# Local attention: queries and keys stored in DRAM by group of 512 tokens

## The chip, the cores and the metric

The kernel runs on one core of a Trainium2 chip. The metric is the device time of one execution in microseconds (us); the median of three runs of the kernel before is 2727.58 us (2727.57 to 2732.12). One further execution was recorded by the hardware profiler; that one took 2732.72 us, of which the trace spans 2730.9 us. A change of 0.2% is 5.5 us.

## What is computed

The program is a chain of four blocks on a tensor of 2 batches x 2048 tokens x 256 features (float32): windowed attention, a feed-forward with experts, causal attention with relative positions, and the feed-forward again, each with a layer norm ahead and a residual behind. The change touches only the first block:

```python
b, l, d = x.shape                      # 2, 2048, 256; 16 heads of 16 features
p = WINDOW // 2                        # 32
q = (x @ Wq.T).reshape(b, l, h, dh)
xp = jnp.pad(x, ((0, 0), (p, p), (0, 0)))
k = (xp @ Wk.T).reshape(b, l + 2 * p, h, dh)
v = (xp @ Wv.T).reshape(b, l + 2 * p, h, dh)
...
scores = jnp.einsum('blhd,blwhd->blhw', q, kw) * scale   # 64 keys around each query
attn = jax.nn.softmax(scores, axis=-1)
out = jnp.einsum('blhw,blwhd->blhd', attn, vw).reshape(b, l, d)
return out @ Wo.T + bo
```

So a query sees 64 keys: 32 on its left, itself and 31 on its right. Outside the sequence the padded tokens give keys and values of zero.

## The kernel before

Six stages follow one another, with a barrier of all engines between them: `pa` (projections for the windowed attention, to about 120 us), `wa` (windowed attention, 121 to 466 us), `fa` (feed-forward), `pb`, `ca` (causal attention, by far the longest) and `fb`. The two attention stages read what the projection stage before them left in DRAM.

**Stage pa** (`project_stage`, with `rel` false) goes through 8 groups of 512 tokens, four turns of two groups (k = 0, 1). For each group, PE transposes the normed input and computes four results of 128 features x 512 tokens: q = 0, 1 are the two halves of the queries, q = 2, 3 those of the keys. Each is split into three bf16 parts (high, middle, low) in `parts[:, k, q, 0:3, :]`: ACT writes the high part (`high`), DVE the rest, ACT the middle one, POOL the low one. SyncE (SP) waits for the low part and issues one DMA (L191) of the three parts into `qk_a`, a DRAM tensor `(2, 3, D, B, L + 2 * PAD)`: queries or keys, part, feature, batch, token with a margin of PAD = 32 columns at both ends. One partition's part is 512 bf16 = 1,024 bytes. After the four it waits for `v_out` and issues the store of the values (L200). It also issues the loads of the inputs ahead (L185). Before the turns it writes the margin columns of both ends of both batches with zeros (L171, four DMAs from the tile `edge`, each 12 x 128 pieces of 64 bytes) and the margins of the values (L174). SP's turns are emitted by `for_turns_ends`: the first and the last written out, a loop over those between. ACT's `high` waits until the parts buffer's last store (one turn earlier) has landed.

**Stage wa** (`window_stage`) holds the three parts stacked on partitions: tile `qs` has 96 partitions (six copies of 16 features: parts 0, 1, 2, 0, 1, 0) and tile `ks` the same with parts 2, 1, 0, 1, 0, 0, so that one bf16 matmul with 96 rows gives the product of the split operands. Each is two buffers (k = 0, 1) of 16 heads x 512 queries, or 16 heads x 576 keys (`KEYS = GROUP + WINDOW`). SP loads one group of queries by three DMAs (`STACK_RUNS`: 48, 32 and 16 partitions, L950), and one of keys by three (L960), then the inputs (L955) and the values (two DMAs, L968). The rows of a DMA are picked in DRAM by `stack_rows`:

```python
STACK_RUNS = ((0, 3, 0, 0), (3, 2, 0, 1), (5, 1, 0, 2))
...
    rows = qk[a, first, bass.ds(h, heads), batch, bass.ds(col, cols)]
    pitch = list(rows.ap[0])[0]
    return bass.AP(rows.tensor, rows.offset, [[H * pitch, copies * DH], [pitch, heads], [1, cols]])
```

The feature rows are ordered by feature within a head, then head, so one partition takes 16 neighbouring rows, one per head. In DRAM they lie `B * (L + 64)` elements = 8,448 bytes apart, so a partition's data are 16 pieces of 1,024 bytes (queries) or 1,152 bytes (keys). The first two groups are loaded at the stage's start in the order q, k, x, v of group 0 and then of group 1; later ones are issued at the third tile of each group, when the buffer's last scores are done, and between them SP stores the outputs (L996).

The compute runs in items of 4 heads x 128 queries, 16 per group, 128 in all: PE scores (L1134 mask, L1139), DVE maximum and subtraction (L1048, L1053), ACT exponential (L1090), PE transposes (L1150), ACT copy (L1097), PE product with the values (L1165), ACT copy (L1104), PE transpose back (L1175), DVE division (L1062, L1067); per tile PE turns and projects (L1182, L1191) and DVE adds the residual (L1078). PE's first scores wait for `q_loaded[0]` and `k_loaded[0]` (L1129, L1130). PE, DVE and ACT have their turns written out as SP has, with one loop for the turns between the first and the last.

Of the kernel before, what the change touches and what calls it, by code (L numbers as in the profile page):

```python
# [10 lines left out]
BF16 = mybir.dt.bfloat16  # L11
# [7 lines left out]
WINDOW = 64  # L19
PAD = WINDOW // 2  # L20
GROUP = 512
TILES = GROUP // P
MAX_REL = 256
LN_EPS = 1e-5
# [17 lines left out]
def stack_rows(qk, a, first, copies, h, heads, batch, col, cols):  # L42

    rows = qk[a, first, bass.ds(h, heads), batch, bass.ds(col, cols)]
    pitch = list(rows.ap[0])[0]
    return bass.AP(rows.tensor, rows.offset, [[H * pitch, copies * DH], [pitch, heads], [1, cols]])


class Stage:
# [55 lines left out]
def project_stage(nc, name, x, wq_t, wk_t, wv_t, qk, v, pek0=None, pev0=None):  # L105
# [5 lines left out]
    rel = pek0 is not None  # L111
    off = 0 if rel else PAD
    turns = NTOK // GROUP // 2
    with Stage(nc, name) as s:
        ident, zeroed, ident_ready = s.sb("ident", [P, P]), s.sem("zeroed"), s.sem("ident_ready")
        w = s.sb("w", [P, 3, CK, D])
# [26 lines left out]
            for n in ("qk_done", "high_done", "rest_done", "mid_done", "low_done", "parts_stored"))  # L143
        v_done, v_out, v_stored = (s.sems(n, 2) for n in ("v_done", "v_out", "v_stored"))
        edges_stored = s.sem("edges_stored")
        edge, edges_set = s.sb("edge", [P, 2 * 3 * CK, PAD], BF16), s.sem("edges_set")
        vedge = s.sb("vedge", [PAD, H, DH + 1])

        passed = s.sem("passed")
# [3 lines left out]
        @block.sync  # L153
        def _(sp):
            sp.dma_start(xg[:, 0, :, :], xv[0, 0, :, :, :]).then_inc(x_loaded[0], 16)
            for n, src in enumerate((wq_t, wk_t, wv_t)):
                sp.dma_start(w[:, n, :, :], src.rearrange("(k p) f -> p k f", p=P)).then_inc(w_loaded, 16)
            if rel:
                for ck in range(CK):
                    sp.dma_start(kbias[:, 1 + ck:2 + ck],  # L160
                                 bass.AP(pek0.tensor, pek0.offset + ck * (P // H), [[1, P // H], [0, H], [1, 1]]))\
                        .then_inc(bias_loaded, 16)
                sp.dma_start(vbias[:, :], bass.AP(pev0.tensor, pev0.offset, [[0, P], [1, DH]])).then_inc(bias_loaded, 16)
            sp.dma_start(xg[:, 1, :, :], xv[0, 1, :, :, :]).then_inc(x_loaded[1], 16)
            if not rel:

                sp.wait_ge(edges_set, 3)
                for bb in range(B):
                    for c0 in (0, PAD + L):
                        rows = qk[0, 0, 0:P, bb, c0:c0 + PAD]  # L170
                        sp.dma_start(bass.AP(rows.tensor, rows.offset,  # L171
                                             [list(rows.ap[0]), [P * rows.ap[0][0], 2 * 3 * CK], [1, PAD]]),
                                     edge[:, :, :]).then_inc(edges_stored, 16)
                        sp.dma_start(v[bb, c0:c0 + PAD, :], vedge[:, :, :].rearrange("p h d -> p (h d)")).then_inc(edges_stored, 16)  # L174

            def turn(t, first, last):
                done, ahead = sp.snap(t + 1), sp.snap(t + 1)
                col = sp.snap((t % 2) * (2 * GROUP) + off)
                batch = sp.snap(t // 2)
                tile = sp.snap((t % 2) * (2 * TILES))  # L180
                for k in range(2):
                    if not last:

                        sp.wait_ge(normed[k], done)
                        sp.dma_start(xg[:, k, :, :], xv[ahead, k, :, :, :]).then_inc(x_loaded[k], 16)  # L185
                    for q in range(4):
                        a, ck = q // 2, q % 2
                        sp.wait_ge(low_done[k][q], done)
                        sp.sem_inc(passed, 1)
                        dst = qk[a, :, ck * P:(ck + 1) * P, batch, bass.ds(col + k * GROUP, GROUP)]  # L190
                        sp.dma_start(dst.rearrange("a f c -> f a c"), parts[:, k, q, :, :])\  # L191
                            .then_inc(parts_stored[k][q], 16)
                    sp.wait_ge(v_out[k], done)
                    sp.sem_inc(passed, 1)
                    if rel:
                        dst = v[batch, :, :, bass.ds(tile + k * TILES, TILES), :]
                        sp.dma_start(dst.rearrange("h p i d -> p h i d"), vout[:, k, :, :, :]).then_inc(v_stored[k], 16)
                    else:
                        dst = v[batch, bass.ds(col + k * GROUP, GROUP), :]
                        sp.dma_start(dst.rearrange("(i p) c -> p i c", p=P),  # L200
                                     vout[:, k, :, :, :].rearrange("p i h d -> p i (h d)")).then_inc(v_stored[k], 16)

            for_turns_ends(sp, turns, turn)
            for k in range(2):
                for q in range(4):
                    sp.wait_ge(parts_stored[k][q], 16 * turns)
                sp.wait_ge(v_stored[k], 16 * turns)
            if not rel:
                sp.wait_ge(edges_stored, 16 * B * 2 * 2)
# [114 lines left out]
        def _(act):  # L324
# [8 lines left out]
            def high(t, k, q, first):  # L333
                act.wait_ge(qk_done[k][q], t + 1)
                if not first:
                    act.wait_ge(parts_stored[k][q], t * 16)
                column = max(0, q - 1)
                nc.scalar.activation(parts[:, k, q, stored_at(q // 2, 0), :], ps_qk[:, q, :], ACT.Identity,
                                     bias=kbias[:, column:column + 1], scale=SCORE_SCALE if q < 2 else 1.0)\
                    .then_inc(high_done[k][q], 1)  # L340
# [509 lines left out]
def window_stage(nc, name, x, out, qk, v, wo_t, bo):  # L850
# [16 lines left out]
    with Stage(nc, name) as s:  # L867
# [68 lines left out]
        def u_batch(u):  # L936
            return u // 2

        def u_col(u):
            return (u % 2) * (2 * GROUP)  # L940

        @block.sync
        def _(sp):
            sp.dma_start(wo_sb[:, :, :], wo_t.rearrange("(k p) f -> p k f", p=P)).then_inc(w_loaded, 16)
            sp.dma_start(bo_sb[:, :], bass.AP(bo.tensor, bo.offset, [[0, P], [1, D]])).then_inc(w_loaded, 16)

            def load_q(k, u):
                batch, col = u_batch(u), u_col(u)
                for n, copies, left, right in STACK_RUNS:
                    sp.dma_start(qs[n * DH:(n + copies) * DH, k, :, :],  # L950
                                 stack_rows(qk, 0, left, copies, 0, H, batch, col + (PAD + k * GROUP), GROUP))\
                        .then_inc(q_loaded[k], 16)

            def load_x(k, u):
                sp.dma_start(xg[:, k, :, :], xv[u, k, :, :, :]).then_inc(x_loaded[k], 16)  # L955

            def load_k(k, u):
                batch, col = u_batch(u), u_col(u)
                for n, copies, left, right in STACK_RUNS:
                    sp.dma_start(ks[n * DH:(n + copies) * DH, k, :, :],  # L960
                                 stack_rows(qk, 1, right, copies, 0, H, batch, col + k * GROUP, KEYS))\
                        .then_inc(k_loaded[k], 16)

            def load_v(k, u):
# [961 lines left out]
def hybrid_layer_kernel(nc, a, out):  # L1926
# [3 lines left out]

    x0 = a["x"].rearrange("b l c -> (b l) c")
    x1, x2 = (scratch(f"x{n}", (NTOK, D)) for n in (1, 2))
    qk_a = scratch("qk_a", (2, 3, D, B, L + 2 * PAD), BF16)
    v_a = scratch("v_a", (B, L + 2 * PAD, H * (DH + 1)))
    qk_b = scratch("qk_b", (2, 3, D, B, L), BF16)
    v_b = scratch("v_b", (B, H, P, L // P, DH + 1))
# [37 lines left out]
```

## Time and profile before

| what | us |
|---|---|
| median of three runs | 2727.58 |
| the profiled execution | 2732.72 |
| its span in the trace | 2730.9 |
| stage pa, first instruction to the last store's issue | 0 to 117 |
| stage wa, first instruction to the last output | 121 to 466 |

Times in the trace are counted from the start of the span. "PEclk" is the TensorE clock granted, as a share of full speed. "DMA" is the mean busy share of the core's 16 DMA engines (overlapping transfers can bring it over 1), GB/s what they moved. In the rows "SPq" is SP issuing a DMA: its duration is how long the issue took, not the transfer. "<-" after an idle time names what ended it; "issue" means that the profile shows nothing that the engine waited for.

### The profile page before, as it was taken

The numbers are of one execution on the slowest core, as the hardware profiler recorded it, in microseconds if no ns is written. First come the engines' busy times: TensorE is split into PE (matmuls) and PEld (weight loads), VectorE is DVE, ScalarE is ACT, GpSimd is POOL, SyncE is SP. The second block draws the span as 40 slices with busy tenths as digits, with TensorE's granted clock in tenths as the row PEclk, the third lists the DMA queues.
The fourth block names the chain that finished last, engine by engine and source line by source line (L and its number), as shares of the span: only waits on it lengthen the run. The fifth ranks groups of instructions, "written<-read, shape, count | busy, mean of one in ns | idle before, by whom it ended". The sixth has DMA issues, their size and how long they took to land. (4 is left out here: it accounts for less than half of the span.)

```text
span 2730.9 us, 55840 instructions
## 1 busy us (share of the span) xinstructions
PE 2425.3 (89%) x17253; PEld 1421.4 (52%) x17316; DVE 1752.3 (64%) x5647; ACT 1561.4 (57%) x3230; POOL 106.0 (4%) x110
## 2 busy tenths in 40 slices
PE   7678787999968499999999999999999999799998
PEld 4345454666645254444544444444444454457666
DVE  6467576222237388888888888888888887522221
ACT  3346465332324277777777777777777776433332
POOL 2300000000013000000000000000000000000000
PEclk9889898999989699999999999999999999899999
DMA  5697782411027699988988898888888898531100
GB/s 176 190 174 140 135 143 66 117 47 46 17 86 201 181 269 278 260 266 249 267 251 259 257 275 260 257 257 258 265 260 261 257 268 238 161 98 39 46 16 16
DMA packets 472944, 498.74 MB, mean 183 GB/s; under 512 B 115973, under 2 KB 432825, under 8 KB 472761
## 3 DMA queue, kind: packets, MB, share of 16 engines
q1 hardware_dynamic: 472760, 496.64, 66.1%
q8 instruction: 74, 1.21, 0.2%
q14 instruction: 110, 0.89, 0.1%
HBM read 276.27 MB, written 220.21 MB: 182 GB/s over the span
## 5 line engine op out<-in xcount | busy, mean ns | idle before, releaser
L1620 DVE TENSOR_REDUCE ca_top<-ca_ps 128x1 f32<-128x512 f32 (+3 forms) x896 | 501.5, 584 | 43.6 <-PE ca_ps L1801 36.5
L1736 ACT ACTIVATE ca_pt<-ca_ps 128x512 f32<-128x512 f32 (+3 forms) x896 | 430.2, 527 | 85.8 <-PE ca_ps L1832 75.9
L1801 PE MATMUL ca_ps<-ca_ks,ca_qs 96*128 96x512 bf16 (+3 forms) x1408 | 416.3, 339 | 40.9 <-DVE ca_top L1636 23.0
L1881 PE MATMUL ca_ps_o<-ca_pt,ca_vh 128*17 128x512 f32 (+3 forms) x2560 | 391.4, 547 | 1.9 <-issue 0.9
L1747 ACT ACTIVATE ca_p<-ca_p,ca_negtop 128x384 f32<-128x384 f32 (+2 forms) x512 | 309.8, 605 | 30.7 <-DVE ca_negtop L1641 29.9
L1832 PE MATMUL ca_ps<-ca_qs,ca_ks 99*128 99x512 bf16 (+3 forms) x896 | 268.0, 347 | 22.7 <-DVE ca_pt L1414 19.3
L1636 DVE CUSTOM_DVE_ANT_0 ca_p<-ca_ps,ca_bias 128x384 f32<-128x384 f32 (+2 forms) x512 | 270.6, 529 | 22.5 <-issue 22.1
L1810 PE MATMUL ca_ps<-ca_ident,ca_p 128*128 128x128 f32 x1440 | 250.5, 280 | 21.1 <-ACT ca_p L1747 11.4
L1708 ACT ACTIVATE ca_r_sb<-ca_ps 128x512 f32<-128x512 f32 x256 | 152.9, 599 | 117.0 <-PE ca_ps L1777 115.1
L1801 PEld LDWEIGHTS ca_ps<-ca_ks,ca_qs 96*128 96x128 bf16 x1408 | 133.4, 98 | 163.1 <-DVE ca_top L1636 42.0
L1708 ACT ACTIVATE ca_wt<-ca_ps 128x512 f32<-128x512 f32 x192 | 115.6, 602 | 155.4 <-PE ca_ps L1788 153.2
L1810 PEld LDWEIGHTS ca_ps<-ca_ident,ca_p 128*128 128x128 f32 x1440 | 173.5, 144 | 46.6 <-issue 26.0
L1414 DVE COPY ca_pt<-ca_ps 128x384 f32<-128x384 f32 (+2 forms) x256 | 129.3, 505 | 90.1 <-PE ca_ps L1810 49.5
L1788 PEld LDWEIGHTS ca_ps<-ca_ident,ca_w 128*128 128x128 f32 x1024 | 110.7, 141 | 130.6 <-issue 116.8
L1881 PEld LDWEIGHTS ca_ps_o<-ca_pt,ca_vh 128*17 128x17 f32 x2560 | 97.0, 96 | 150.7 <-issue 104.1
L1788 PE MATMUL ca_ps<-ca_ident,ca_w 128*128 128x128 f32 x1024 | 167.3, 286 | 4.3 <-DMA ca_w<-prob_rows 3.0
L1881 PE MATMUL ca_ps_o<-ca_wt,ca_pev_d 128*17 128x512 f32 x512 | 137.3, 600 | 0.0
L1097 ACT ACTIVATE wa_pt<-wa_ps_p 128x512 f32<-128x512 f32 x128 | 76.5, 597 | 98.9 <-PE wa_ps_p L1150 98.8
L1708 ACT ACTIVATE ca_pt<-ca_ps 128x384 f32<-128x384 f32 x256 | 128.2, 501 | 3.3 <-PE ca_ps L1810 3.0
L1048 DVE TENSOR_REDUCE wa_top<-wa_ps_s 128x4 f32<-128x512 f32 x128 | 88.6, 692 | 53.9 <-PE wa_ps_s L1139 50.2
L1832 PEld LDWEIGHTS ca_ps<-ca_qs,ca_ks 99*128 99x128 bf16 x896 | 84.5, 100 | 66.6 <-DVE ca_pt L1414 22.9
L770 PE MATMUL fb_ps_h<-fb_xt,fb_sw 128*128 128x512 f32 x256 | 115.3, 600 | 0.9 <-DVE fb_xt L605 0.9
(212 smaller groups left out, 3768.9 us busy)
## 6 DMA issues: line engine op xcount, KB each, us to landing
ca_bias<-bias_rows SPq DMA_DIRECT2D x256, 384.0 KB, 4.4
prob_rows<-ca_p SPq DMA_DIRECT2D x256, 384.0 KB, 4.5
bias_rows<-ca_r_sb SPq DMA_DIRECT2D x256, 256.0 KB, 4.4
ca_w<-prob_rows SPq DMA_DIRECT2D x256, 256.0 KB, 4.0
qk_a<-pa_parts SPq DMA_DIRECT2D x32, 384.0 KB, 2.6
qk_b<-pb_parts SPq DMA_DIRECT2D x32, 384.0 KB, 2.7
wa_vh<-v_a SPq DMA_DIRECT2D x16, 544.0 KB, 14.1
wa_ks<-qk_a SPq DMA_DIRECT2D x8, 864.0 KB, 17.5
```

The lines of the kernel that those rows point to most:

```text
L770: last = nc.tensor.matmul(ps_h[:, 2 * (c % 2) + n, :], w[:, ck, c * P:(c + 1) * P], xt[:, k, ck, :], start=ck == 0, stop=ck == CK - 1)
L1414: copy(pt[:, b0:b0 + blocks, (i % 4) * P:(i % 4 + 1) * P], ps[:, bank, 0:blocks * P].rearrange("p (b q) -> p b q", q=P))\
L1620: nc.vector.tensor_reduce(top[:, m % 2, c:c + 1], ps[:, bank, 0:far[c][1]], AX.X, ALU.max)\
L1636: nc.vector.tensor_tensor_reduce(out=p[:, sl, NEAR - keys:NEAR], in0=ps[:, bank, 0:keys], in1=bias[:, sl, NEAR - keys:NEAR], scale=1.0, sc ...
L1708: return nc.scalar.activation(out, in_, ACT.Copy)
L1736: nc.scalar.activation(pt[:, PT_AT[g % GPH] + b, q0:GROUP], ps[:, bank, q0:GROUP], ACT.Exp)\
L1747: nc.scalar.activation(row, row, ACT.Exp, bias=negtop[:, sl:sl + 1]).then_inc(expd[sl], 1)
L1788: last = nc.tensor.transpose(ps[:, bank, u * MAX_REL + c * P:u * MAX_REL + (c + 1) * P], w[:, j % PAIR_SLOTS, u, c * P:(c + 1) * P], ident ...
L1801: nc.tensor.matmul(ps[:, bank, 0:keys], qs[0:STACK, k, i * P:(i + 1) * P], ks[0:STACK, k, k0:k0 + keys], start=True, stop=True).then_inc(b ...
L1810: last = nc.tensor.transpose(ps[:, bank, b * P:(b + 1) * P], p[:, m % SLOTS, (3 - blocks + b) * P:(4 - blocks + b) * P], ident[:, :])
L1832: nc.tensor.matmul(ps[:, bank, q0:GROUP], ks[:, k, b * P:(b + 1) * P], qs[:, k, gi * GROUP + q0:(gi + 1) * GROUP], start=True, stop=True). ...
L1881: done = nc.tensor.matmul(ps_o[strip * CT:strip * CT + DV, q0:GROUP], left, right[:, q0:GROUP], start=strip not in strips[:n], stop=strip ...
```

## The change

Two DRAM tensors replace `qk_a`: `q_a` with shape (8 groups, 3 parts, 256 features, 512) and `k_a` with shape (12 groups, 3, 256, 576). A key group holds its 512 columns and 32 margin columns on either side; the last four entries of `k_a` (two for each batch) take what lies outside the sequence and are read by nobody. In stage pa:

- the stores of the queries stay one DMA of 384 pieces of 1,024 bytes;
- the stores of the keys (q = 2, 3 of each group) become three DMAs: the 512 columns, the first 32 columns once more into the margin behind the group before, and the last 32 into the margin ahead of the group behind, 384 pieces of 64 bytes each. That is 4 more DMAs for each group, 32 in all;
- the zero margins are 2 DMAs for each batch as before, of half the pieces (768 of 64 bytes), as the queries have none;
- SP's four turns are written out in full; ACT waits for 48 instead of 16 on the keys' buffers.

In stage wa the DMAs are as many as before, to the same partitions with the same bytes, but what a partition reads (16 heads x 512 or 576 columns) is one contiguous run of DRAM: 16,384 or 18,432 bytes, and it is contiguous in its partition of the tile too. Stages pb and ca keep their form. The diff:

```diff
--- before.py
+++ after.py
@@ -19,6 +19,7 @@
 WINDOW = 64
 PAD = WINDOW // 2
 GROUP = 512
+GROUPS_ROW = L // GROUP
 TILES = GROUP // P
 MAX_REL = 256
 LN_EPS = 1e-5
@@ -46,6 +47,13 @@
     return bass.AP(rows.tensor, rows.offset, [[H * pitch, copies * DH], [pitch, heads], [1, cols]])
 
 
+def group_rows(parts, group, first, copies):
+
+    rows = parts[group, first, 0, :]
+    cols = parts.shape[-1]
+    return bass.AP(rows.tensor, rows.offset, [[H * cols, copies * DH], [cols, H], [1, cols]])
+
+
 class Stage:
 
 
@@ -111,6 +119,7 @@
     rel = pek0 is not None
     off = 0 if rel else PAD
     turns = NTOK // GROUP // 2
+    STORED = (16, 16, 16, 16) if rel else (16, 16, 48, 48)
     with Stage(nc, name) as s:
         ident, zeroed, ident_ready = s.sb("ident", [P, P]), s.sem("zeroed"), s.sem("ident_ready")
         w = s.sb("w", [P, 3, CK, D])
@@ -143,7 +152,7 @@
             for n in ("qk_done", "high_done", "rest_done", "mid_done", "low_done", "parts_stored"))
         v_done, v_out, v_stored = (s.sems(n, 2) for n in ("v_done", "v_out", "v_stored"))
         edges_stored = s.sem("edges_stored")
-        edge, edges_set = s.sb("edge", [P, 2 * 3 * CK, PAD], BF16), s.sem("edges_set")
+        edge, edges_set = s.sb("edge", [P, 3 * CK, PAD], BF16), s.sem("edges_set")
         vedge = s.sb("vedge", [PAD, H, DH + 1])
 
         passed = s.sem("passed")
@@ -166,18 +175,33 @@
 
                 sp.wait_ge(edges_set, 3)
                 for bb in range(B):
+                    for u, c0 in ((bb * GROUPS_ROW, 0), ((bb + 1) * GROUPS_ROW - 1, PAD + GROUP)):
+                        rows = qk[1][u, 0, 0:P, c0:c0 + PAD]
+                        pitch = list(rows.ap[0])[0]
+                        sp.dma_start(bass.AP(rows.tensor, rows.offset, [[pitch, P], [P * pitch, 3 * CK], [1, PAD]]),
+                                     edge[:, :, :]).then_inc(edges_stored, 16)
                     for c0 in (0, PAD + L):
-                        rows = qk[0, 0, 0:P, bb, c0:c0 + PAD]
-                        sp.dma_start(bass.AP(rows.tensor, rows.offset,
-                                             [list(rows.ap[0]), [P * rows.ap[0][0], 2 * 3 * CK], [1, PAD]]),
-                                     edge[:, :, :]).then_inc(edges_stored, 16)
                         sp.dma_start(v[bb, c0:c0 + PAD, :], vedge[:, :, :].rearrange("p h d -> p (h d)")).then_inc(edges_stored, 16)
 
+            def store_parts(t, k, q):
+
+                a, ck = q // 2, q % 2
+                u, features = 2 * t + k, slice(ck * P, (ck + 1) * P)
+                if a == 0:
+                    sp.dma_start(qk[0][u, :, features, :].rearrange("a f c -> f a c"), parts[:, k, q, :, :])\
+                        .then_inc(parts_stored[k][q], 16)
+                    return
+                outside = [qk[1][NTOK // GROUP + 2 * (u // GROUPS_ROW) + n, :, features, 0:PAD] for n in range(2)]
+                before = qk[1][u - 1, :, features, PAD + GROUP:GROUP + WINDOW] if u % GROUPS_ROW else outside[0]
+                behind = qk[1][u + 1, :, features, 0:PAD] if (u + 1) % GROUPS_ROW else outside[1]
+                for to, c0, cols in ((qk[1][u, :, features, PAD:PAD + GROUP], 0, GROUP), (before, 0, PAD), (behind, GROUP - PAD, PAD)):
+                    sp.dma_start(to.rearrange("a f c -> f a c"), parts[:, k, q, :, c0:c0 + cols])\
+                        .then_inc(parts_stored[k][q], 16)
+
             def turn(t, first, last):
-                done, ahead = sp.snap(t + 1), sp.snap(t + 1)
-                col = sp.snap((t % 2) * (2 * GROUP) + off)
-                batch = sp.snap(t // 2)
-                tile = sp.snap((t % 2) * (2 * TILES))
+                done, ahead, batch, tile, col = t + 1, t + 1, t // 2, (t % 2) * (2 * TILES), (t % 2) * (2 * GROUP) + off
+                if rel:
+                    done, ahead, batch, tile, col = (sp.snap(x) for x in (done, ahead, batch, tile, col))
                 for k in range(2):
                     if not last:
 
@@ -187,6 +211,9 @@
                         a, ck = q // 2, q % 2
                         sp.wait_ge(low_done[k][q], done)
                         sp.sem_inc(passed, 1)
+                        if not rel:
+                            store_parts(t, k, q)
+                            continue
                         dst = qk[a, :, ck * P:(ck + 1) * P, batch, bass.ds(col + k * GROUP, GROUP)]
                         sp.dma_start(dst.rearrange("a f c -> f a c"), parts[:, k, q, :, :])\
                             .then_inc(parts_stored[k][q], 16)
@@ -200,10 +227,14 @@
                         sp.dma_start(dst.rearrange("(i p) c -> p i c", p=P),
                                      vout[:, k, :, :, :].rearrange("p i h d -> p i (h d)")).then_inc(v_stored[k], 16)
 
-            for_turns_ends(sp, turns, turn)
+            if rel:
+                for_turns_ends(sp, turns, turn)
+            else:
+                for t in range(turns):
+                    turn(t, t == 0, t == turns - 1)
             for k in range(2):
                 for q in range(4):
-                    sp.wait_ge(parts_stored[k][q], 16 * turns)
+                    sp.wait_ge(parts_stored[k][q], STORED[q] * turns)
                 sp.wait_ge(v_stored[k], 16 * turns)
             if not rel:
                 sp.wait_ge(edges_stored, 16 * B * 2 * 2)
@@ -333,7 +364,7 @@
             def high(t, k, q, first):
                 act.wait_ge(qk_done[k][q], t + 1)
                 if not first:
-                    act.wait_ge(parts_stored[k][q], t * 16)
+                    act.wait_ge(parts_stored[k][q], t * STORED[q])
                 column = max(0, q - 1)
                 nc.scalar.activation(parts[:, k, q, stored_at(q // 2, 0), :], ps_qk[:, q, :], ACT.Identity,
                                      bias=kbias[:, column:column + 1], scale=SCORE_SCALE if q < 2 else 1.0)\
@@ -939,26 +970,27 @@
         def u_col(u):
             return (u % 2) * (2 * GROUP)
 
+        def group_of(u, k):
+            return u * 2 + k
+
         @block.sync
         def _(sp):
             sp.dma_start(wo_sb[:, :, :], wo_t.rearrange("(k p) f -> p k f", p=P)).then_inc(w_loaded, 16)
             sp.dma_start(bo_sb[:, :], bass.AP(bo.tensor, bo.offset, [[0, P], [1, D]])).then_inc(w_loaded, 16)
 
             def load_q(k, u):
-                batch, col = u_batch(u), u_col(u)
                 for n, copies, left, right in STACK_RUNS:
                     sp.dma_start(qs[n * DH:(n + copies) * DH, k, :, :],
-                                 stack_rows(qk, 0, left, copies, 0, H, batch, col + (PAD + k * GROUP), GROUP))\
+                                 group_rows(qk[0], group_of(u, k), left, copies))\
                         .then_inc(q_loaded[k], 16)
 
             def load_x(k, u):
                 sp.dma_start(xg[:, k, :, :], xv[u, k, :, :, :]).then_inc(x_loaded[k], 16)
 
             def load_k(k, u):
-                batch, col = u_batch(u), u_col(u)
                 for n, copies, left, right in STACK_RUNS:
                     sp.dma_start(ks[n * DH:(n + copies) * DH, k, :, :],
-                                 stack_rows(qk, 1, right, copies, 0, H, batch, col + k * GROUP, KEYS))\
+                                 group_rows(qk[1], group_of(u, k), right, copies))\
                         .then_inc(k_loaded[k], 16)
 
             def load_v(k, u):
@@ -1930,7 +1962,8 @@
 
     x0 = a["x"].rearrange("b l c -> (b l) c")
     x1, x2 = (scratch(f"x{n}", (NTOK, D)) for n in (1, 2))
-    qk_a = scratch("qk_a", (2, 3, D, B, L + 2 * PAD), BF16)
+    qk_a = (scratch("q_a", (NTOK // GROUP, 3, D, GROUP), BF16),
+            scratch("k_a", (NTOK // GROUP + 2 * B, 3, D, GROUP + WINDOW), BF16))
     v_a = scratch("v_a", (B, L + 2 * PAD, H * (DH + 1)))
     qk_b = scratch("qk_b", (2, 3, D, B, L), BF16)
     v_b = scratch("v_b", (B, H, P, L // P, DH + 1))
```

## Rows read from the trace of the kernel before

**Rows 1.** The page: busy times, and PE's busy tenths in 40 slices.
```profile
PE 2425.3 (89%) x17253; PEld 1421.4 (52%) x17316; DVE 1752.3 (64%) x5647; ACT 1561.4 (57%) x3230; POOL 106.0 (4%) x110
...
PE   7678787999968499999999999999999999799998
```

**Rows 2.** Waits from 147 to 467 us (engine, line, waited for: total us, times, longest).
```profile
PE wa_ps_s L1139 <- DMA wa_ks<-qk_a: 32.2, 1, 32.2
...
PE wa_ps_o L1165 <- issue: 12.5, 6, 4.5
PE wa_ps_p L1150 <- issue: 11.4, 2, 8.2
PE wa_ps_s L1139 <- issue: 10.5, 9, 7.4
...
PE wa_ps_y L1191 <- issue: 4.0, 1, 4.0
```

**Rows 3.** Timeline of SP as stage wa starts (start us, duration us).
```profile
124.44 7.13 SPq L960 DMA_DIRECT2D wa_ks<-qk_a  x3
...
132.85 7.89 SPq L968 DMA_DIRECT2D wa_vh<-v_a  x2
```

**Rows 4.** DMA issues from 121 to 465 us: count, KB each, median us to landing.
```profile
wa_ks<-qk_a SPq DMA_DIRECT2D x8, 864.0 KB, 17.5
wa_qs<-qk_a SPq DMA_DIRECT2D x8, 768.0 KB, 8.6
```

**Rows 5.** Windows: length, busy time per engine, PEclk, DMA share, GB/s.
```profile
124.00:146.00 22.00, 0.00 (x0) 0.00 (x0) 0.00 (x0) 0.00 (x0) 1.87 (x3) 0.50 1.08 160
126.00:130.00 4.00, 0.00 (x0) 0.00 (x0) 0.00 (x0) 0.00 (x0) 0.16 (x1) 0.50 1.09 142
131.00:133.00 2.00, 0.00 (x0) 0.00 (x0) 0.00 (x0) 0.00 (x0) 0.00 (x0) 0.50 1.13 216
136.00:140.00 4.00, 0.00 (x0) 0.00 (x0) 0.00 (x0) 0.00 (x0) 0.00 (x0) 0.50 1.10 137
142.00:144.00 2.00, 0.00 (x0) 0.00 (x0) 0.00 (x0) 0.00 (x0) 0.00 (x0) 0.50 1.10 222
144.00:146.00 2.00, 0.00 (x0) 0.00 (x0) 0.00 (x0) 0.00 (x0) 0.00 (x0) 0.50 1.13 120
148.00:150.00 2.00, 1.59 (x14) 0.60 (x10) 1.78 (x3) 0.36 (x1) 1.58 (x1) 0.50 1.12 370
911.00:914.00 3.00, 0.59 (x2) 0.12 (x2) 2.18 (x7) 0.00 (x0) 0.00 (x0) 0.50 0.96 197
```

**Rows 6.** Timeline of PE in stage wa: its first start and its longest idle times after it.
```profile
147.51 0.64 PE L1139 MATMUL wa_ps_s<-wa_ks,wa_qs 96*64 96x128 bf16 x8 [32.24 <-DMA wa_ks<-qk_a]
...
306.26 0.64 PE L1139 MATMUL wa_ps_s<-wa_ks,wa_qs 96*64 96x128 bf16 x8 [7.36 <-issue]
315.70 0.58 PE L1150 MATMUL wa_ps_p<-wa_ident,wa_pr 128*128 128x128 f32 x2 [8.19 <-issue]
```

**Rows 7.** Windows: the stage's compute, and one of its load stretches.
```profile
147.00:467.00 320.00, 267.58 (x3969) 175.54 (x4032) 231.97 (x544) 187.20 (x416) 18.86 (x8) 0.92 0.68 128
300.00:324.00 24.00, 9.41 (x121) 6.27 (x125) 6.29 (x14) 4.59 (x11) 0.00 (x0) 0.64 1.07 166
```

**Rows 8.** DMA from 121 to 465 us: packets of the queue named instruction.
```profile
q8 instruction: 36, 0.59, 0.8%
```

**Rows 9.** Timeline of SP as stage pa ends.
```profile
114.38 1.49 SPq L191 DMA_DIRECT2D qk_a<-pa_parts  x2
...
116.81 0.37 SPq L200 DMA_DIRECT2D v_a<-pa_vout  x1
```

**Rows 10.** Timeline of SP as stage pa starts: the zero margins.
```profile
3.31 0.51 SPq L171 DMA_DIRECT2D qk_a<-pa_edge  x1
...
10.38 0.43 SPq L171 DMA_DIRECT2D qk_a<-pa_edge  x1
...
11.64 0.42 SPq L185 DMA_DIRECT2D pa_xg<-in_x  x1
```

## The prediction

> **What bounds the kernel now.** I read the page first: PE is busy for 89% of the span, but the slices show that most of this lies in the causal attention, and the busy shares of the whole say nothing of the stage that changes [rows 1]. The change touches only what stage pa stores and stage wa loads, so the next views are the waits, the timelines and the windows of these two stages. In stage wa there is one wait for a transfer of the changed kind: PE's first scores wait 32.2 us for the key load [rows 2]; they start at 147.51 us [rows 6], so 26 us of it lie in the stage itself, which begins at 121. After that no engine waits for a later load of queries or keys; these are issued a group ahead. From 147 to 467 us DVE is the busiest engine after PE, with 232 of 320 us [rows 7]; it does 128 items. The rest of the time is lost mostly in another way: PE stands idle with "issue" as the only reason, in four groups of rows that sum to 12.5 + 11.4 + 10.5 + 4.0 = 38.4 us [rows 2]. Nine of these gaps are over 1 us, 35.1 us together (two of them, 7.36 and 8.19 us, make up 15.6 [rows 6]), and all nine lie in stretches in which loads are running. In the same stretches the queue "instruction" moves 36 packets of 16 KB (0.59 MB over 36) [rows 8]. I take these gaps for PE's next instructions being fetched behind the data; that is an inference, as the profile names no releaser.
>
> So two things in stage wa can pay: the first load, fully exposed, and the length of the load stretches, through PE's gaps.
>
> **What limits the loads.** The load of one group of queries and keys is 3.34 MB: the DMAs of 48 partitions are 768 and 864 KB [rows 4], and those of 32 and 16 partitions add two thirds and one third, so twice 1,632 KB. From 124 to 146 us the DMA engines are full (share 1.08) but move only 160 GB/s [rows 5]. The loads of the values, with pieces of 1,088 bytes into 128 partitions, reach 370 GB/s two microseconds later [rows 5]. If the size of the piece were the cause, values and keys would go alike. What differs is the destination, and the three DMAs of each stack show it: 142 GB/s while 48 partitions are written, 216 with 32; then for the keys 137, 222, and 120 with 16 partitions [rows 5]. The pieces of the three are the same, only the partitions differ, and keys repeat what queries did. Most of the slowness is therefore in the destination, which the change leaves as it is.
>
> The Trainium skill has a rule for this, in "SBUF — State Buffer", Door 1: The DMA port swizzle: the bandwidth follows from how many of the 16 ports the partitions reach, 8 partitions to a port. By it partitions 0 to 47 reach 8 ports, and two thirds of the bytes go to four of them; at the page's 435 GB/s over 16 ports I estimate 163 GB/s for the first DMA, 218 for the second and 109 for the third, 20.5 us for a group. The trace's 142, 216 and 120 agree with the order and nearly with the size. By that rule alone the gain at the start would be nearly nothing.
>
> Something is left for the piece. Stage ca loads the same stack shape (48, 32 and 16 partitions) from the other tensor with pieces of a whole row of 2,048 columns, 4,096 bytes. Its first six DMAs run from 911 to 914 us at 197 GB/s [rows 5]. Against the 160 that is a fifth faster for pieces four times as long. The new pieces are 16 and 18 KB, longer than anything that the trace shows on this queue.
>
> **The change, part by part.**
>
> Start of stage wa: 3.34 MB at 160 GB/s take 20.9 us, at 197 they take 17.0 us: a gain of 3.9 us. Bounds: none (the destination sets all), and the rate of the values, 370 GB/s: 9.0 us, a gain of 11.9. I take the middle row, because it alone has the same partitions.
>
> Later loads: seven more groups, whose q and k shorten by the same 3.9 us each in a stretch of about 30 us (q, k, x and v), 13%. No one waits for them, so the only effect is on PE's gaps: 13% of 35.1 us is 4.6 us. Bounds: 0, and with the load at 370 GB/s a stretch of 18 us, 40% of 35.1: 14.0 us. What a long piece does to a fetch may have the other sign and is a rival below. SP's issues get shorter too (the three of ks block SP for 7.13 us, those of the values for 7.89, because the descriptors find no room [rows 3]); SP is not on the path then, so this is costed at nothing. Its cover is the issuing a group ahead.
>
> Key stores in stage pa: 4 more DMAs per group on SP. A DMA with 1,536 pieces of 64 bytes took 0.43 us to issue [rows 10], so I take 0.43 us for each of the new ones with 384 pieces: four are 1.7 us a group, where the stage takes 117/8 = 14.6 us a group and SP mostly waits. Queued behind them on SP are the store of the values and the load of the inputs two groups ahead. In the last group: the stores of q2 and q3 are issued from 114.38 to 115.87 us and the values' at 116.81, when v_out comes [rows 9]. Two margins fit between the first two (0.75 us free against 0.86), two behind (0.86 of 0.94): values' store 0 to 0.1 us later. The pieces themselves: four DMAs of 1,536 were moved in at most 3.31 to 11.64 us [rows 10], 1.36 ns a piece, so 768 behind q3 hold the last store by at most 1.0 us. ACT's wait for the parts buffer comes a turn (25 us) later and hides the rest. The barrier at 121 us waits for the landings, so this part is exposed: 0 to 1.1 us, I take 0.5. Should the cover be gone (each DMA 1 us instead of 0.43), 2.3 us a group would show at v's store, some 2 us at the end.
>
> Zero margins, half the pieces: SP and DMA get up to 4 us of room before 11.6 us [rows 10], where only the next inputs wait, needed much later: nothing. SP's unrolled turns and the other address arithmetic: a few instructions of an engine that waits: nothing. The query stores are unchanged in pieces: nothing.
>
> Sum: -3.9 - 4.6 + 0.5 = -8.0 us. On the profiled execution's 2732.7 that gives 2724.7 us; it lay 5.1 us above the median, and the difference applies alike: 2727.6 - 8.0 = 2719.6 us.
>
> **The rivals.**
>
> A, large gain: the gathering of short pieces from rows 8,448 bytes apart is the cause, and one run per partition goes at the values' rate. -11.9 - 14.0 + 0.5 = -25.4: 2702 us. For it: the engines are busy at 1.08 and would be so with slow reads as well. Against it: the three rates by partitions, and 197 GB/s with pieces four times as long. PE's gaps could also shrink by themselves, if a fetch queues behind a number of descriptors instead of bytes; that ends here as well.
>
> B, no change: the destination sets all, or the run of 16 KB is not used as one piece (the access pattern still names 16 rows of 512). Then 2727.6 + 0.5 = 2728 us. For it: 137 GB/s for pieces of 1,152 bytes beside 142 for 1,024, so a longer piece gains nothing there.
>
> C, slower: long pieces hold up PE's instruction blocks. If a block on its DMA engine must wait for the piece in front, that piece takes, at 142/16 = 8.9 GB/s for an engine, 1,024/8.9 = 0.12 us now and 16,384/8.9 = 1.8 us after. With one such wait in each of the nine gaps: +16.6 us; -3.9 + 0.5 + 16.6 = +13.2: 2741 us. Two thirds of the 36 blocks fall in load stretches, and if each delay were a gap it would be 24 x 1.8 = 43 us. It decides from 0.4 us a gap on (9 x 0.4 = the 3.4 us of the start and the stores). For it: the gaps of 7.36 and 8.19 us are within a load and show that a fetch can wait very long. Against it: in these waits many short pieces passed, so bytes in front may count either way. The Trainium skill, in "DMA: Bandwidth & Descriptors", Queues, rings and completion order, has an engine switch between queues only after a whole packet; no row here tells how many pieces a packet holds.
>
> A slower granted clock goes with the gaps: 0.64 of full from 300 to 324 us, behind the longest two [rows 7], so it follows whichever of these holds.
>
> **How the numbers follow.** A change of this kernel is measured from about 0.2%, 5.5 us. Chances: the forecast's case (-3 to -15 us) 0.40, of which 0.07 lies within 5.5 us; A 0.16; B 0.21; C 0.23. Faster 0.33 + 0.16 = 0.49, same 0.07 + 0.21 = 0.28, slower 0.23. The range goes from 2698, a little below A, to 2746, a little above C's first price. The forecast's own range is 2712 to 2725.
>
> **What the profile after would show.** The packets of the page fall if the runs are one piece (24 loads of queries and of keys now make 24,576 packets of 1 to 1.2 KB). The load at the start: windows near 200 GB/s, PE's first scores at 143.6 us plus 0.5 instead of 147.5. If the three DMAs still show three different rates, the destination is confirmed; all near 370 would be A; unchanged, B. PE's "issue" rows sum to about 34 us; above 50 is C, below 25 A. SP's row for ks is far below 7.13 us. The start of stage wa moves from 121 us by less than 1.1 us. The prediction is wrong if the loads' rate does not move, or if PE's gaps move by more than the loads do.

## The result and the profile after

The changed kernel takes 2750.7 us at the median of eight runs (2738.96 to 2760.81), the kernel before beside it 2732.4 us (eight runs, 2727.57 to 2740.01). The ratio is 1.0066 with an interval of 1.0041 to 1.0090: slower by 0.66%, where 0.3% faster was forecast and 2746 us was the upper end of the range. The profiled execution of the changed kernel took 2746.5 us, with a span of 2744.7 against 2730.9.

From the page of the changed kernel:

```profile
DMA packets 459631, 499.33 MB, mean 182 GB/s; under 512 B 125700, under 2 KB 417976, under 8 KB 457912
```

1,719 packets are now of 8 KB or more: the runs of 16,384 and 18,432 bytes are moved as one piece each (96 x 2 x 8 = 1,536 of them; the other 183 were there before). The change does what it says.

The timeline of SP where stage pa ends and wa starts; it answers to [rows 9] and [rows 3]:

```profile
109.78 2.09 SPq L191 DMA_DIRECT2D q_a<-pa_parts  x2
113.22 3.42 SPq L198 DMA_DIRECT2D k_a<-pa_parts  x6
116.75 0.45 SPq L227 DMA_DIRECT2D v_a<-pa_vout  x1
121.34 0.38 SPq L978 DMA_DIRECT2D wa_wo<-in_a_wo_t  x1
...
122.28 1.35 SPq L983 DMA_DIRECT2D wa_qs<-q_a  x3
123.67 2.30 SPq L992 DMA_DIRECT2D wa_ks<-k_a  x3
```

The margins cost nothing at the stage's end: the values' store is issued at 116.75 us (116.81 before) and the next stage starts at 121.34. SP issues the key loads in 2.30 us instead of 7.13.

The windows of the first load, and of the stage from the first scores to its end, in the changed kernel (they answer to [rows 5] and [rows 7]; the last three columns are PEclk, DMA share and GB/s):

```profile
126.00:130.00 4.00, 0.00 (x0) 0.00 (x0) 0.00 (x0) 0.00 (x0) 0.14 (x1) 0.50 0.97 201
131.00:133.00 2.00, 0.00 (x0) 0.00 (x0) 0.00 (x0) 0.00 (x0) 0.00 (x0) 0.50 0.93 223
136.00:140.00 4.00, 0.00 (x0) 0.00 (x0) 0.00 (x0) 0.00 (x0) 0.00 (x0) 0.50 0.93 209
...
143.40:479.00 335.60, 285.93 (x4032) 179.88 (x4032) 232.41 (x544) 187.33 (x416) 18.83 (x8) 0.88 0.60 122
```

And PE's waits in that stage, and its two longest idle times, which answer to [rows 2] and [rows 6]:

```profile
PE wa_ps_s L1166 <- DMA wa_ks<-k_a: 29.2, 1, 29.2
PE wa_ps_p L1182 <- issue: 13.4, 2, 10.4
PE wa_ps_o L1197 <- issue: 13.3, 5, 3.3
PE wa_ps_s L1166 <- issue: 10.8, 1, 10.8
PE wa_ps_s L1171 <- issue: 6.8, 2, 4.2
```

```profile
313.63 0.60 PE L1166 MATMUL wa_ps_s<-wa_mask,wa_identb 128*128 128x512 bf16 x1 [10.81 <-issue]
325.79 0.58 PE L1182 MATMUL wa_ps_p<-wa_ident,wa_pr 128*128 128x128 f32 x2 [10.37 <-issue]
```

Where the 13.8 us of the span are: the first scores start at 143.35 us instead of 147.51 (-4.2; the trace of before lacks the record of the mask product ahead of it, and the first product of queries and keys starts 3.6 us earlier, at 143.87); from there to the next stage's first load it is 335.7 us instead of 320.3 (+15.4); the rest of the program is 2265.7 instead of 2263.1 us (+2.6; it varied by up to 20 us between the profiles of kernels that leave it alone, so this can't be told from nothing). Within the 15.4, PE's gaps put down to issue grow from 38.4 to 44.3 us (+5.9), 5.6 us of it in the two longest (21.2 us together instead of 15.6). What is left, 9.5 us, goes with the clock. Its mean in the stage falls from 0.92 to 0.88. As it has two levels, 1.2 and 2.4 GHz, a mean of 0.92 is 16% of 320 us, 51 us, at the lower one, and 0.88 is 24% of 336 us, 81 us. 30 us more at the lower level stand beside the 9.5 us.

These are single profiles, and the stage scatters. Second profiles had 324.6 us, 40.1 us of gaps and a mean clock of 0.91 for the kernel before, 335.6 us, 48.1 us and 0.89 for the changed one. What holds over the profiles of all kernels below, but for the one with limited loads, is that the stage's time outside the gaps goes with its mean clock: 270 us at 0.98, 274 at 0.95, 282 to 289 from 0.92 to 0.90, and 287 to 293 from 0.89 to 0.87.

### The profile page after: what moved, and what is told of

Its sections match the earlier page's. It is cut to its first block and busy times, and to the rows that moved or that the text cites. A ratio compares the mean times of both kernels' runs of the same rounds, so it can differ in the third digit from the quotient of the medians.

```text
span 2744.7 us, 55878 instructions
## 1 busy us (share of the span) xinstructions
PE 2440.4 (89%) x17316; PEld 1425.8 (52%) x17316; DVE 1753.6 (64%) x5647; ACT 1560.2 (57%) x3230; POOL 105.7 (4%) x110
## 5 line engine op out<-in xcount | busy, mean ns | idle before, releaser
L1652 DVE TENSOR_REDUCE ca_top<-ca_ps 128x1 f32<-128x512 f32 (+3 forms) x896 | 501.3, 583 | 46.1 <-PE ca_ps L1833 39.7
L1668 DVE CUSTOM_DVE_ANT_0 ca_p<-ca_ps,ca_bias 128x384 f32<-128x384 f32 (+2 forms) x512 | 270.3, 528 | 23.3 <-issue 22.9
L1842 PE MATMUL ca_ps<-ca_ident,ca_p 128*128 128x128 f32 x1440 | 249.9, 279 | 21.2 <-ACT ca_p L1779 11.8
```

The costliest lines, as they stand in the source:

```text
L1652: nc.vector.tensor_reduce(top[:, m % 2, c:c + 1], ps[:, bank, 0:far[c][1]], AX.X, ALU.max)\
L1668: nc.vector.tensor_tensor_reduce(out=p[:, sl, NEAR - keys:NEAR], in0=ps[:, bank, 0:keys], in1=bias[:, sl, NEAR - keys:NEAR], scale=1.0, sc ...
L1842: last = nc.tensor.transpose(ps[:, bank, b * P:(b + 1) * P], p[:, m % SLOTS, (3 - blocks + b) * P:(4 - blocks + b) * P], ident[:, :])
```

## The experiments

Each kernel is compared with runs of the kernel before on the same chip. Twelve runs of a kernel scatter by some 5 us, so a ratio is known to about 0.15%; the last two kernels had six and five runs. The intervals in brackets are of 95%.

**The change again, and pieces cut short.** The tiles `qs` and `ks` got spare bytes behind each head or each fourth, so that the runs break while DRAM and stores stay; the third kernel keeps the long pieces and limits what is queued.

```diff
-        qs = s.sb("qs", [STACK, 2, H, GROUP], BF16)
+        qs = s.sb("qs", [STACK, 2, H // PIECE_HEADS, PIECE_HEADS * GROUP + 32], BF16)
...
-                    sp.dma_start(qs[n * DH:(n + copies) * DH, k, :, :],
+                    sp.dma_start(qs[n * DH:(n + copies) * DH, k, :, 0:PIECE_HEADS * GROUP],
```

```diff
                         load_q(k, ahead)
+                        sp.wait_ge(q_loaded[k], all_runs)
                         load_k(k, ahead)
+                        sp.wait_ge(k_loaded[k], all_runs)
```

> The changed kernel once more, beside the others on one chip. PE's gaps put down to issue in stage wa sum to 44 us in its first profile, against 38 before. Each theory expects 0.4 to 1.0% above the kernel before; this run only sets the base for the three beside it.

> The DRAM tensors by group and the stores stay as changed; the tiles qs and ks get 64 spare bytes behind each head, so that each load falls into pieces of 1,024 and 1,152 bytes again. Theory 1 (long pieces hold up PE's instruction blocks): the time falls back to that of the kernel before within 0.2%, PE's issue gaps to 38 us, the first scores start at 147 us again. Theory 2 (the layout in DRAM or the 64-byte stores are the cause): the time stays 0.4 to 1.0% above the kernel before, with gaps near 44 us. Theory 3 (SP no longer blocks while it issues, so more bytes of load queue ahead of a fetch): SP blocks again for 7 us in the key loads, and the time falls as by theory 1; the run with limited loads tells these two apart.

> The same with 64 spare bytes behind every fourth head: pieces of 4,096 and 4,608 bytes. Theory 1: a piece holds a fetch for a quarter of the time, so gaps near 40 us, while most of the gain at the start stays (the rows of stage ca showed 197 GB/s for 4,096 bytes): 0 to 4 us below the kernel before. Theory 2: 0.4 to 1.0% above before. Theory 3: as the changed kernel, since so few pieces still leave SP unblocked: 0.4 to 1.0% above.

> The changed kernel with its long pieces, but SP waits for the queries' load to land before it issues the keys', and for the keys' before it issues x and v, so less is queued at one time. Theory 1: the gaps stay at 44 us or more (pieces as long as ever), time 0.4 to 1.2% above before. Theory 2: the same. Theory 3: gaps at or under 38 us, and but for some 2 us per wait at the stage's start the time of the kernel before.

Measured against before: the change again 1.0053 (1.0036 to 1.0070); pieces of 1 KB 1.0038 (1.0022 to 1.0055); of 4 KB 1.0060 (1.0040 to 1.0081); limited 1.0063 (1.0035 to 1.0091). PE's issue gaps summed to 48.1, 39.7, 47.2 and 41.4 us, the two longest were 8.3 and 9.7; 6.84 and 8.45; 8.9 and 9.5; 5.9 and 8.1 us. Limiting the queue shortened the gaps by 6.7 us but cost as much in waiting: the first scores came 28.9 us after the stage's first DMA instead of 25.8, and PE waited 3.7 us for the values. Short pieces bring the gaps back to those before, yet most of the loss stays; the intervals of 1.0053 and 1.0038 overlap, so the price of the long piece is not told from nothing by the time alone. The two longest gaps tell a part of it. With pieces of 1 KB and three loads for a stack they sum to 15.3 to 16.3 us in all eight profiles of kernels that keep PE's branch, whatever the layout in DRAM; with pieces of 4 or 16 KB for queries and keys to 17.4 to 21.2 us in four; with the loads limited to 14.0. So long pieces queued together do lengthen these two, by 1 to 6 us. With 1 KB pieces, by group:

```profile
313.23 0.64 PE L1173 MATMUL wa_ps_s<-wa_ks,wa_qs 96*64 96x128 bf16 x8 [6.84 <-issue]
...
322.94 0.59 PE L1184 MATMUL wa_ps_p<-wa_ident,wa_pr 128*128 128x128 f32 x2 [8.45 <-issue]
```

A gain of 4 KB pieces, which I had expected from stage ca, is not there. The windows of the first load with 4 KB pieces:

```profile
128.00:131.00 3.00, 0.00 (x0) 0.00 (x0) 0.00 (x0) 0.00 (x0) 0.00 (x0) 0.50 1.02 153
...
136.00:141.00 5.00, 0.00 (x0) 0.00 (x0) 0.00 (x0) 0.00 (x0) 0.00 (x0) 0.50 1.01 135
142.00:144.00 2.00, 0.00 (x0) 0.00 (x0) 0.00 (x0) 0.00 (x0) 0.00 (x0) 0.50 1.06 217
```

They are near those of 1 KB pieces [rows 5]. With all pieces of 16 KB and more, the first scores came 22.0, 25.8, 26.3 and 23.3 us after the stage's first DMA in four profiles; in six of the layout before it took 25.3 to 26.5 us. The long piece brings 0 to 4 us here, 1.4 on average.

**What PE's gaps are.** PE's four turns of stage wa written out, in both kernels; the kernel before once more; and queries alone by group.

```diff
-            for_turns_ends(engine, turns, turn)
+            if engine is nc.tensor:
+                for t in range(turns):
+                    turn(t, t == 0, t == turns - 1)
+            else:
+                for_turns_ends(engine, turns, turn)
```

```diff
-    qk_a = scratch("qk_a", (2, 3, D, B, L + 2 * PAD), BF16)
+    qk_a = (scratch("q_a", (NTOK // GROUP, 3, D, GROUP), BF16),
+            scratch("k_a", (3, D, B, L + 2 * PAD), BF16))
```

> The kernel before once more, for a profile on the same chip as its rivals: time within 0.1% of the runs of before. If stage wa's gaps (35 us over 1 us) and its length of 320 us repeat, the eight to fifteen us that the changed kernel and the two with short pieces have more in this stage are real; if they scatter by 8 us, only the medians of the times can be used.

> The kernel before with PE's four turns of stage wa written out, so that PE never branches back there. If the idle times put down to issue are instructions being fetched behind the loads, the two longest ones (7.36 and 8.19 us, at the branch back at 299 us) shrink to 2 to 5 us like those without a branch: 8 to 12 us faster (0.3 to 0.4%). If they were something else of the stage, no change.

> The changed kernel with PE's turns of stage wa written out. Its two longest gaps (10.81 and 10.37 us) should go to 3 to 5 us: 12 to 15 us faster than the changed kernel. If the loss against before lies in these two gaps, it ends within 0.15% of the kernel before with PE written out; if it lies in every load stretch, it stays 0.3 to 0.4% behind that one.

> The kernel before with the queries alone stored by group (runs of 16,384 bytes for the query loads); the keys, their zero margins, SP's loop and the number of stores stay as before. Theory 1 (pieces of 16 KB hold up PE's blocks): some 0.3% slower than before, half of the change's loss, gaps over 38 us. Theory 2 (the keys' part is the cause: margins written from neighbours and the pitch of 1,152 bytes): no change within 0.1%. Theory 4 (reading any tensor laid out by group is what costs, whatever the piece): 0.2 to 0.4% slower.

Measured: before again 0.9996 (0.9980 to 1.0012); before with PE written out 0.9968 (0.9950 to 0.9986), 7.8 us less at the median; the change with PE written out 0.9984 (0.9967 to 1.0001); queries only 1.0018 (1.0002 to 1.0034), below the 0.3% that theory 1 had and at the low end of theory 4. Where the branch back had cost 7.12 and 8.18 us on this chip, one gap is left in the same stretch:

```profile
318.57 0.41 PE L1169 MATMUL wa_ps_o<-wa_pt,wa_vh 128*17 128x64 f32 x5 [4.59 <-issue]
```

So the two longest gaps belong to the branch back during a load. That PE's next instructions arrive late there fits this; the profile names no releaser. Of the change's 0.5 to 0.7% some 0.16% is left between the two kernels with PE written out, with intervals that overlap, so much of the loss seems to be at that branch. By the two ratios the changed kernel gained some 19 us from it, more than the 12 to 15 expected; but it ran on another chip.

**Rows, padding, margins, SP's turns.** The changed kernel with its rows 8,448 bytes apart again; and parts done alone.

```diff
-    qk_a = (scratch("q_a", (NTOK // GROUP, 3, D, GROUP), BF16),
-            scratch("k_a", (NTOK // GROUP + 2 * B, 3, D, GROUP + WINDOW), BF16))
+    qk_a = (scratch("q_a", (NTOK // GROUP, 3, D, B * (L + 2 * PAD)), BF16),
+            scratch("k_a", (NTOK // GROUP + 2 * B, 3, D, B * (L + 2 * PAD)), BF16))
```

> The changed kernel, its tensors by group and all its stores, but each row of q_a and k_a is 8,448 bytes apart from the next as in the kernel before, so the pieces are 1,024 and 1,152 bytes again and lie as far apart as ever. The tiles are not padded. Theory A (what costs is reading rows packed close in DRAM, as in the run with short pieces of packed rows, 0.38% over before): back to before within 0.15%. Theory B (the 32 more DMAs of margins, SP's written-out turns): 0.3 to 0.5% over before, as with the packed rows.

> The kernel before with nothing changed but 64 spare bytes behind each head in the tiles qs and ks. It tests whether the padding itself costs the 0.38% of the run with pieces of 1 KB. Theories A and B expect no change within 0.15%; if it is 0.2% or more slower, the padding is to blame there and packed rows with short pieces cost little.

> The kernel before with only SP's four turns of stage pa written out. It has 38 instructions more or fewer of an engine that mostly waits. If the written-out turns carry the rest, 0.3% slower than before; every other theory expects no change within 0.15%.

> The kernel before with the 32 margin DMAs of the changed kernel added behind the keys' stores, of the same size (384 pieces of 64 bytes), into a DRAM tensor that nobody reads. If the margin stores carry the rest, 0.3% slower, and stage pa or wa shows where; otherwise no change within 0.15%, since stage pa ended at the same time with them as without.

> The changed kernel without the 32 margin DMAs in its turns: all margins are instead filled with zeros before the first turn, so keys at the edges of groups are missing from the result. If these DMAs carry the rest, it is 0.3% faster than the changed kernel, 0.2 to 0.3% over before; if the loads do, it stays 0.5 to 0.6% over before.

> Only the queries by group, but with 64 spare bytes behind each head in the tile, so that their loads fall into pieces of 1,024 bytes. With pieces of 16 KB the same kernel was 0.18% slower than before. If the long piece is what costs there, no change against before within 0.15%; if the layout by group is, 0.2 to 0.3% slower.

The edits of the last four: in the kernel before, SP's `for t in range(turns)` as in the change; two further stores behind each of the keys' into a tensor of their own; in the changed kernel the loop over `before` and `behind` taken out and `edge` stored to all groups ahead, so that the result lacks the keys next to a group; and queries by group with the padded tile.

Measured: wide rows 1.0029 (1.0015 to 1.0044); padding 1.0007 (0.9989 to 1.0026); SP written out 1.0007 (0.9991 to 1.0023); margins added 1.0008 (0.9995 to 1.0021); the change without the margin stores 1.0055 (1.0036 to 1.0073); queries by group in short pieces 1.0025 (1.0009 to 1.0040). None of padding, SP's turns and margins costs what can be measured alone; that small costs of the three add up is not excluded (the upper bounds are 0.26, 0.23 and 0.21%). Every kernel that keeps PE's branch and whose loads read tensors by group is slower, with short pieces and long, packed rows and wide: 0.2% with the queries alone, 0.3 to 0.4% with both and short pieces, 0.5 to 0.7% with both and longer ones. The wide rows contradict the expectation that packed rows are what costs. Their profile has 42.8 us of gaps, and this window:

```profile
147.40:478.50 331.10, 273.56 (x3969) 178.97 (x4031) 232.11 (x544) 187.55 (x416) 18.86 (x8) 0.89 0.65 123
```

Neither explains the loss. The padded kernel, no slower than before, had 43.4 us of gaps, and the one with added margin stores, no slower at the median, had 332.2 us from the first scores at a mean clock of 0.87 (its profiled execution took 2747.3 us, its median is 2736.9). With short pieces by group the gaps were 39.7 to 42.8 us, in kernels as fast as before 37.9 to 43.4. So the profiles do not show where these 0.2 to 0.4% are spent, and why a by-group tensor with short pieces costs them is not settled. Its first address in a row and the place of the other tensors in DRAM both move with it, and neither was tried alone.

**What sets the loads' rate.** The kernel before, with six parts in DRAM instead of three and one load of 96 partitions for the queries and one for the keys of a group; then with PE written out as well.

```diff
-                        dst = qk[a, :, ck * P:(ck + 1) * P, batch, bass.ds(col + k * GROUP, GROUP)]
-                        sp.dma_start(dst.rearrange("a f c -> f a c"), parts[:, k, q, :, :])\
+                        for n, copies, left, right in STACK_RUNS:
+                            at = right if a else left
+                            dst = qk[a, n:n + copies, ck * P:(ck + 1) * P, batch, bass.ds(col + k * GROUP, GROUP)]
+                            sp.dma_start(dst.rearrange("a f c -> f a c"), parts[:, k, q, at:at + copies, :])\
...
-                for n, copies, left, right in STACK_RUNS:
-                    sp.dma_start(qs[n * DH:(n + copies) * DH, k, :, :],
+                sp.dma_start(qs[:, k, :, :],
```

> The kernel before, with six stacked parts instead of three in DRAM (three stores for each of one, twice the bytes stored by stage pa) so that queries and keys of a group load by one DMA each into all 96 partitions; pieces stay at 1,024 and 1,152 bytes. If the partitions that a DMA writes set its rate (142 GB/s with 48, 216 with 32, 120 with 16), 96 partitions load at 280 to 330 GB/s: 10 to 12 us for a group instead of 21, first scores 8 to 10 us earlier, PE's gaps 38 -> 25 to 30 us; stage pa ends 1 to 3 us later; time 0.4 to 0.7% below before. If the gathering of short pieces sets it, the rate stays near 160 and the time rises by stage pa's part.

> The same with PE's turns of stage wa written out. The two effects should add but for the gaps they share: 0.7 to 0.9% below the kernel before. If the partitions do not set the rate, 0.2 to 0.3% below, as by the written-out turns alone.

Measured: 2705.1 us, 0.9893 (0.9867 to 0.9920), and 2695.4 us, 0.9847 (0.9825 to 0.9869). Pieces are as short as ever, and still the first load runs at 223 GB/s; from the first scores the stage takes 296 and 278 us instead of 320. Windows of the first of the two, then the stage of the second and PE's waits in it:

```profile
129.00:146.00 17.00, 0.00 (x0) 0.00 (x0) 0.00 (x0) 0.00 (x0) 1.26 (x2) 0.50 1.08 223
147.30:443.10 295.80, 259.66 (x3969) 171.13 (x4031) 231.17 (x544) 187.24 (x416) 18.85 (x8) 0.95 0.58 137
```

```profile
146.70:424.60 277.90, 255.78 (x3969) 169.04 (x4031) 230.92 (x544) 187.09 (x416) 18.86 (x8) 0.98 0.61 146
```

```profile
PE wa_ps_o L1176 <- issue: 4.2, 5, 1.9
PE wa_ps_s L1150 <- issue: 2.1, 2, 1.4
PE wa_ps_p L1161 <- issue: 1.3, 1, 1.3
```

The rate fell short of the 280 to 330 that I expected; 223 is no more than the 209 to 234 GB/s that loads into 32 partitions reached, so for 96 something else limits, and no run shows what. The edit also makes one DMA of three and reads six stored copies where three parts were read, the high one three times over; these were not tried apart. Stage pa ends some 4 to 5 us later instead of 1 to 3 (wa starts at 125.70 us instead of 121.35), and little is gained at the start; the gain is in PE's gaps, 21.9 us and then 7.6 instead of 38 to 40, and in the clock, 0.95 and 0.98. Both kernels are faster than before and after; the second is the best of this study, by 1.5%. The gains, 1.1 and 1.5%, are larger than the 0.4 to 0.7 and 0.7 to 0.9% expected.

## Why the prediction was wrong

**What bounds the stage**: right. The views named the first load and PE's gaps, and writing PE's turns out shows that the two longest belong to the branch back. That they are late instructions stays the inference that fits.

**What limits the loads**: right in part. With pieces of 1 and 4 KB the rate follows the partitions written. With 16 KB the second profile of the change shows the same order (158, 234 and 160 GB/s), the first nearly none (201, 223 and 209). One load of 96 partitions ran at 223 GB/s, so the partitions are not the only limit. The rule on SBUF's ports in the Trainium skill, "SBUF — State Buffer", Door 1: The DMA port swizzle, gives the order of the three rates with short pieces, and was the better guide for the first term than the row of stage ca that I took. The 201 and 209 GB/s lie above the 163 that I had estimated from its figure for 48 partitions; there the measurement decides.

**Start of stage wa, -3.9 us**: -4.2 in the first profile, 1.4 us on average over four profiles with long pieces, so too large by more than half, and the agreement of the first profile was luck. The 197 GB/s from stage ca did not carry over.

**Later loads, -4.6 us**: this is the step that failed, in sign. I scaled PE's gaps with the length of the load stretches; they grew from 38 to 40 us to 44 to 48 us, though SP was free sooner. And I gave the clock no price of its own: the first pair of profiles has 5.9 us more of gaps and 9.5 us more outside them, at a lower mean clock, the second pair 8.0 and 3.0 us. The layout in DRAM itself was put at nothing too, and with short pieces it went with a loss of 0.2 to 0.4% whose cause is open.

**Key stores, +0.5 us**: nothing to be seen at the stage's end; the added stores alone give 1.0008, which can't be told from none or from 0.5 us. **Margins at the start, SP's turns**: nothing that can be measured.

**Rivals**: A is refuted, no change of pieces gave a large gain. B was nearly right of the loads' rate, but not of the time. C ended on the right side and near the size (2741 us forecast; the difference is 18 us where it said 13), and its mark, gaps above 50 us, was not reached. Its mechanism shows at the branch back, where long pieces made the two longest gaps 1 to 6 us longer, not in all nine gaps as it had it. It is at most a part: cut pieces brought the gaps back to 39.7 us, but the time stayed 0.38% above before. The rest hangs on the by-group tensors and is open.

## What to carry to other kernels

Read the rates of transfers that differ only in their partitions before you blame the piece; if the rate follows the partitions, first try to change what a DMA writes, as one load of 96 partitions in place of three did here (-1.1%), and not how long its pieces are. In a stage whose PE program is long, look for "issue" gaps within load stretches and add a price for the lower clock that comes with it, here 0.4 to 1.6 us for each us of gap in three pairs of profiles (5.9 and 9.5, 8.0 and 3.0, and 30.8 and 11.6 us between the kernel before and the best one); a branch back placed where a load starts is worth writing out (-0.3%). Where an edit meets such gaps, its sign can't be read from the bytes it saves.

## What was not expected of the hardware

The same loads went with a longer time when the tensor was laid out by group: 0.2% for the queries alone in 1 KB pieces (1.0025), whether rows lay 1 KB or 8 KB apart for both tensors (1.0038 and 1.0029), with no change in the rate of the first load (144 and 133 GB/s in its windows with packed rows and short pieces). And nearly all of PE's gaps went, from 40 to 7.6 us, when the same number of bytes was loaded into 96 partitions at once and PE did not branch, with the mean clock of the stage up from 0.92 to 0.98.
